# Attention kernel: work for head pairs that do not exist taken out of both ends of the loop, and the shared layer placed among the steps of the last batch's router

### Which function is being tuned?

```python
def _L0_attn_a_ref(x, w_q, w_k, w_v, w_u, b_u):
    q = (x @ w_q).reshape(bs, n, h, hd)
    k = (x @ w_k).reshape(bs, n, h, hd)
    v = (x @ w_v).reshape(bs, n, h, hd)
    ...
    dot = jnp.einsum('bqhd,bkhd->bhqk', q, k)
    causal = jnp.tril(jnp.ones((n, n), dtype=bool))
    dot = jnp.where(causal, dot, jnp.asarray(-jnp.inf, dtype=dot.dtype))
    att = jax.nn.softmax(dot, axis=-1)
    out = jnp.einsum('bhqk,bkhd->bqhd', att, v).reshape(bs, n, h * hd)
    return out @ w_u + b_u

def _L0_ffn_ref(hidden_states, router_weight, expert_bias, w1, w2, sw1, sw2):
    logits = x @ router_weight.T
    scores = jax.nn.sigmoid(logits)
    _, top_idx = jax.lax.top_k(scores + expert_bias[None, :], K)
    ...
    y = jnp.einsum('ecf,efh->ech', hmid, w2).reshape(E * CAP, h)
    ...
    out = jnp.zeros((t, h), x.dtype).at[token_of].add(y_pair)
    shared = jax.nn.gelu(x @ sw1.T, approximate=True) @ sw2.T
    return (out + shared).reshape(b, s, h)

x = L0_attn_a_x
x = x + _L0_attn_a_ref(_layernorm(x, axis=-1), ...)
x = x + _L0_ffn_ref(_layernorm(x, axis=-1), ...)
...
```

### Which lines change?

In the first pair, the turns of probabilities in step 0, the value sums of steps 0 and 1, the output projections, and the turning, widening and use of the inverse row sums are left out, on every engine that takes part, and so are the memsets and the one product that put zeros where they read. In the last pair the q, k and v fills, their copies, roundings and splits are left out. Semaphores are raised at the start by what the missing steps would have added, and a function counts the fills that are done. Behind the loop the shared layer's first products no longer come after the router's logits but between the turning of `y`, the turning of `x`, the logits and the mask; ScalarE's queue is ordered alike; and the slot product moves from behind the shared layer to ahead of its last group.

```diff
@@ -545,10 +545,17 @@
         FILLS = [("q", 0, "act"), ("q", 1, "act"), ("k", 0, "dve"), ("k", 1, "act"),
                  ("y", 0, "dve"), ("y", 1, "dve"), ("v", 0, "act"), ("v", 1, "act")]
         FIRST = [f for f in FILLS if f[0] != "y"]
-        A_PAIR = sum(f[2] == "act" for f in FILLS)
-        D_PAIR = sum(f[2] == "dve" for f in FILLS)
-        A_FIRST = sum(f[2] == "act" for f in FIRST)
-        D_FIRST = sum(f[2] == "dve" for f in FIRST)
+
+        def filled(pair, i):
+            return pair >= 1 if FILLS[i][0] == "y" else pair < NP - 1
+
+        def fills_done(pair, n, eng=None):
+            first = sum(eng in (None, f[2]) for f in FIRST)
+            return first + sum(filled(p, i) and eng in (None, FILLS[i][2])
+                               for p in range(pair + 1) for i in range(BT if p < pair else n))
+
+        def fill_copied(pair, kind, eng):
+            return fills_done(pair, max(n + 1 for n in range(BT) if FILLS[n][0] == kind), eng)
 
         FREE = [S[h][:, GC:] for h in range(2)]
         LAST = [G[:, :], O[:, :]]
...
                 return eng_copy(Q2[OWN[h], par, h, :], QT[OWN[h], :])
             return eng_copy(KH[(OWN if n == 1 else OTHER)[h], par, h, :], KT[OWN[h], :])
 
-        def g_before(fills, n, eng):
-            return sum(f[2] == eng for f in fills[:n])
-
-        def copied(fills, kind, who):
-
-            return g_before(fills, max(n + 1 for n in range(len(fills)) if fills[n][0] == kind), who)
-
+        def first_copied(kind, eng):
+            return sum(f[2] == eng for f in FIRST[:max(n + 1 for n in range(len(FIRST)) if FIRST[n][0] == kind)])
 
         PART_ACT = [2, 4, 6]
         PART_DVE = [3, 4, 5]
...
@@ -581,6 +583,7 @@
+        M7 = len(blocks_of(BT - 1))
...
@@ -607,11 +610,6 @@
 
             @block.gpsimd
             def _(pool):
-                nc.gpsimd.memset(probs[:, :, 1, :], 0.0)
-                nc.gpsimd.memset(V[:, 1, :, :], 0.0)
-                nc.gpsimd.memset(OT[:, :], 0.0)
-                nc.gpsimd.memset(PT[:, :, 0, :], 0.0)
-                nc.gpsimd.memset(rowsum[:, 1, :, :], 1.0)
...
@@ -630,7 +628,7 @@
                 for u in range(2):
 
                     nxt = 2 * ((j + 1) % 4) + u
-                    sp.wait_ge(proj_ready, len(FIRST) + (2 * j + u) * BT)
+                    sp.wait_ge(proj_ready, fills_done(2 * j + u, 0))
...
@@ -642,10 +640,10 @@
                     if n >= PAIRS and n % PAIRS == 7:
                         route.sp_store_w(sp, n // PAIRS - 1)
             sp.wait_ge(scores_ready, 2 * BT * NP)
-            sp.wait_ge(k_split, 4 * (NP + 1))
-            sp.wait_ge(q_split, 2 * (NP + 1))
-            sp.wait_ge(part_act, 3 * (NP + 1))
-            sp.wait_ge(part_dve, 3 * (NP + 1))
+            sp.wait_ge(k_split, 4 * NP)
+            sp.wait_ge(q_split, 2 * NP)
+            sp.wait_ge(part_act, 3 * NP)
+            sp.wait_ge(part_dve, 3 * NP)
             for h in range(2):
                 sp.dma_start(keylow[h * E:(h + 1) * E, :], keyrow_in[:, 0:T // 2]).then_inc(w_loaded, 16)
             for c in range(B):
...
@@ -681,17 +679,17 @@
 
         @block.tensor
         def _(pe):
-            pe.sem_inc(run_turned, ONE)
-            pe.sem_inc(summed, ONE)
+            pe.sem_inc(run_turned, ONE + 2 * M7)
+            pe.sem_inc(summed, ONE + 2)
+            pe.sem_inc(rinv_turned, 2)
             pe.wait_ge(pair_loaded[0], 16)
             pe.wait_ge(cst_loaded, 32)
             for n, (kind, half, _) in enumerate(FIRST):
-                pe.wait_ge(g_act, g_before(FIRST, n, "act"))
-                pe.wait_ge(g_dve, g_before(FIRST, n, "dve"))
+                pe.wait_ge(g_act, sum(f[2] == "act" for f in FIRST[:n]))
+                pe.wait_ge(g_dve, sum(f[2] == "dve" for f in FIRST[:n]))
                 pair_fill(kind, half, 0, 0, 0)
             pe.wait_ge(cst_cast, 2)
 
-            nc.tensor.matmul(O[:, :], OT[:, 0:P], OT[:, 0:GC], start=True, stop=True)
             def scores(j, u, i, h):
                 s = 2 * BT * j + BT * u + i
                 if i == 0:
...
@@ -742,7 +740,10 @@
                 last.then_inc(summed, 1)
 
             def turn_y(b, banks):
-                pe.wait_ge(g_dve, D_FIRST + (b + 1) * PAIRS * D_PAIR + (g_before(FILLS, 6, "dve") if b < B - 1 else 2))
+                if b < B - 1:
+                    pe.wait_ge(g_dve, fills_done((b + 1) * PAIRS, 6, "dve"))
+                else:
+                    pe.wait_ge(g_dve, fills_done(NP - 1, BT, "dve") + 2)
                 for h in range(2):
                     for k in range(GT):
...
@@ -805,22 +806,26 @@
                         kind, half, _ = FILLS[i]
                         if i == 0:
                             pe.wait_ge(pair_loaded[1 - u], 16 * (j + 1) if u == 0 else 16 * (j + 2))
-                        pe.wait_ge(g_act, A_FIRST + (2 * j + u) * A_PAIR + g_before(FILLS, i, "act"))
-                        pe.wait_ge(g_dve, D_FIRST + (2 * j + u) * D_PAIR + g_before(FILLS, i, "dve"))
-                        if kind == "y":
-                            pe.wait_ge(ot_scaled, 2 * (2 * j + u) + 1 + half)
-                            pe.wait_ge(wu_loaded[1 - u], 16 * (j + 1))
-                        n = (2 * (j % 4) + 1 if u == 0 else 2 * ((j + 1) % 4)) if kind == "v" else 0
-                        pair_fill(kind, half, 1 - u, n, (2 * j + u + 1) // PAIRS % B)
-                        if i == 2:
+                        if filled(2 * j + u, i):
+                            pe.wait_ge(g_act, fills_done(2 * j + u, i, "act"))
+                            pe.wait_ge(g_dve, fills_done(2 * j + u, i, "dve"))
+                            if kind == "y":
+                                pe.wait_ge(ot_scaled, 2 * (2 * j + u) + 1 + half)
+                                pe.wait_ge(wu_loaded[1 - u], 16 * (j + 1))
+                            n = (2 * (j % 4) + 1 if u == 0 else 2 * ((j + 1) % 4)) if kind == "v" else 0
+                            pair_fill(kind, half, 1 - u, n, (2 * j + u + 1) // PAIRS)
+                        if i == 2 and j + u:
                             route_banks_read(pe, 2 * j + u)
                             turn_rinv(2 * j + u, 0)
-                        turn(j, u, i, 0)
+                        if j + u + i:
+                            turn(j, u, i, 0)
                         scores(j, u, i, 1)
-                        if i == 2:
+                        if i == 2 and j + u:
                             turn_rinv(2 * j + u, 1)
-                        sum_values(j, u, i)
-                        turn(j, u, i, 1)
+                        if j + u or i >= 2:
+                            sum_values(j, u, i)
+                        if j + u + i:
+                            turn(j, u, i, 1)
                         if i == 0:
                             route_products(pe, 2 * j + u)
 
...
@@ -834,32 +839,35 @@
             pe.wait_ge(wu_loaded[1], 16 * (J + 1))
             for half in range(2):
                 pe.wait_ge(ot_scaled, 2 * NP + 1 + half)
-                pe.wait_ge(g_act, A_FIRST + NP * A_PAIR)
-                pe.wait_ge(g_dve, D_FIRST + NP * D_PAIR + half)
+                pe.wait_ge(g_act, fills_done(NP - 1, BT, "act"))
+                pe.wait_ge(g_dve, fills_done(NP - 1, BT, "dve") + half)
                 pair_fill("y", half, 1, PAIRS - 1, 0)
 
-            pe.wait_ge(o_copied, 2 * NP + 1)
             pe.wait_ge(route_loaded, 16 * 6)
-            turn_y(B - 1, LAST)
-            pe.wait_ge(x_added, 2 * B)
-            route.pe_turn_x(pe, B - 1, LAST)
-            route.pe_logits(pe, B - 1, LAST[0])
             pe.wait_ge(exp_ready, EXP0 + 2 * BT * NP)
             pe.wait_ge(ot_scaled, 2 * NP + 2)
             pe.wait_ge(pt_dve, ONE + NP * EV_PAIR + ev_count(-1))
             pe.wait_ge(pt_act, ONE + NP * EV_PAIR + ev_count(-1))
             shared_first(0)
+            pe.wait_ge(o_copied, 2 * NP + 1)
+            turn_y(B - 1, LAST)
             shared_first(1)
             shared_second(0)
             shared_first(2)
+            pe.wait_ge(x_added, 2 * B)
+            route.pe_turn_x(pe, B - 1, LAST)
             shared_second(1)
+            route.pe_logits(pe, B - 1, LAST[0])
+            shared_first(3)
+            shared_second(2)
             route.pe_turn_mask(pe, B - 1, LAST[1])
-            for q in range(2, NG):
+            for q in range(3, NG):
+                if q == NG - 1:
+                    pe.wait_ge(route.scored, B)
+                    route.pe_slots(pe, LAST[0])
                 if q + 1 < NG:
                     shared_first(q + 1)
                 shared_second(q)
-            pe.wait_ge(route.scored, B)
-            route.pe_slots(pe, LAST[0])
 
         def empty_act(kind, half, par):
...
@@ -873,7 +881,8 @@
         @block.scalar
         def _(act):
             act.sem_inc(exp_ready, EXP0)
-            act.sem_inc(pt_act, ONE)
+            act.sem_inc(pt_act, ONE + M7)
+            act.sem_inc(o_copied, 1)
```

(71 more changed lines are left out.)

### What does the profiler show before the change?

The page is one execution under the profiler, slowest core; times in us unless marked ns, Lnnn a source line. Parts: engine busy times, 40 slices in busy tenths (PEclk is TensorE's granted clock), DMA queues, the critical chain, the costliest instruction groups (busy, mean ns, idle before and its releaser), DMA issues. The chain is left out here.

```text
span 1763.8 us, 34044 instructions
## 1 busy us (share of the span) xinstructions
PE 1609.9 (91%) x12558; PEld 1245.4 (71%) x12558; DVE 1184.4 (67%) x2430; ACT 906.9 (51%) x1953; POOL 656.8 (37%) x393
## 2 busy tenths in 40 slices
PE   4799999999999999999999999999887997658799
PEld 2577777777777777777777777777665775546677
DVE  4466776667667866766776776777644685568567
ACT  2466666666665666666666666666531202123110
POOL 1633445334444433544433454333337002042700
PEclk8899999999999999999999999999988998958899
DMA  3000000000000000000000000000412000030201
GB/s 88 1 11 6 6 6 6 11 6 6 18 6 6 16 6 6 6 18 6 10 12 6 6 6 18 10 6 12 107 32 54 1 1 10 1 97 6 54 5 44
DMA packets 49535, 32.25 MB, mean 18 GB/s; under 512 B 11616, under 2 KB 48224, under 8 KB 49120
## 3 DMA queue, kind: packets, MB, share of 16 engines
q1 hardware_dynamic: 47072, 25.37, 5.4%
q0 software_dynamic: 2304, 4.72, 1.1%
HBM read 21.69 MB, written 8.39 MB: 17 GB/s over the span
## 5 line engine op out<-in xcount | busy, mean ns | idle before, releaser
L936 ACT ACTIVATE probs<-S,negmax 128x640 f32<-128x640 f32 (+7 forms) x512 | 379.7, 742 | 359.7 <-DVE negmax L1105 355.7
L1105 DVE TENSOR_REDUCE negmax<-S 128x1 f32<-128x640 f32 (+7 forms) x512 | 386.3, 755 | 247.0 <-PE S L709 226.5
L706 PE MATMUL S<-wide 128*128 128x512 f32 (+3 forms) x1536 | 400.0, 368 | 16.4 <-POOL wide L1173 11.5
L726 PEld LDWEIGHTS TP<-ident,probs 128*128 128x128 f32 x2320 | 255.6, 141 | 157.2 <-issue 93.4
L726 PE MATMUL TP<-ident,probs 128*128 128x128 f32 x2320 | 354.9, 280 | 12.3 <-ACT PT L903 8.3
L1173 POOL TENSOR_TENSOR wide<-KT,wide 64x1024 fp32r<-64x1024 f32 x132 | 321.5, 2436 | 109.1 <-ACT wide L886 93.0
L739 PE MATMUL O<-PT,V 128*64 128x128 f32 x4668 | 311.6, 278 | 0.0
L1166 POOL TENSOR_TENSOR wide<-QT,wide 64x1024 fp32r<-64x1024 f32 x66 | 156.5, 2372 | 357.1 <-ACT wide L886 328.2
L1036 DVE COPY PT<-TP 128x512 f32<-128x512 f32 (+3 forms) x386 | 203.0, 554 | 128.5 <-PE TP L726 126.4
L706 PEld LDWEIGHTS S<-wide 128*128 128x128 f32 x1536 | 252.6, 191 | 46.3 <-issue 22.7
L739 PEld LDWEIGHTS O<-PT,V 128*64 128x64 f32 x4668 | 249.5, 136 | 20.4 <-issue 5.5
(11 more groups left out here) (246 smaller groups left out, 1976.4 us busy)
## 6 DMA issues: line engine op xcount, KB each, us to landing
wqk<-wqk_in SPq DMA_DIRECT2D x34, 128.0 KB, 2.1
table<-xn_f SPq DMA_DIRECT2D x8, 512.0 KB, 3.5
w<-w_in SPq DMA_DIRECT2D x8, 512.0 KB, 8.2
wu<-wu_in SPq DMA_DIRECT2D x33, 64.0 KB, 2.1
X<-x_in SPq DMA_DIRECT2D x4, 512.0 KB, 6.2
table<-weights_f SPq DMA_DIRECT2D x8, 256.0 KB, 2.6
out<-X SPq DMA_DIRECT2D x8, 256.0 KB, 2.3
keylow<-keyrow_in SPq DMA_DIRECT2D x2, 512.0 KB, 6.0
```

What stands on the lines that cost most here:

```text
L706: nc.tensor.matmul(S[h][:, a * P:b * P], Q2[:, u, h, i * P:(i + 1) * P], part[:, u, h, a * P:b * P], start=part is KH, stop=part is KL and ...
L726: last = nc.tensor.transpose(TP[n % 2][:, (k - a) * P:(k - a + 1) * P], probs[:, h, pi % 2, k * P:(k + 1) * P], ident[:, :])
L936: nc.scalar.activation(probs[:, h, i % 2, 0:w], S[h][:, 0:w], ACT.Exp, bias=negmax[:, i % 2, h:h + 1], accum_out=rowsum[:, u, i, h:h + 1]) ...
L1105: nc.vector.tensor_reduce(out=negmax[:, i % 2, h:h + 1], in_=S[h][:, 0:(i + 1) * P], op=ALU.max, axis=AX.X, negate=True).then_inc(max_read ...
```

### How fast was the old version?

| what | value |
|---|---|
| time, median of 3 (lowest to highest) | 1770.92 us (1765.73 to 1770.97) |
| time of the profiled execution, its span | 1765.99 us, 1763.8 us |
| TensorE (PE) busy | 1609.9 us, 91% of the span |
| VectorE (DVE), ScalarE (ACT), GpSimd (POOL) busy | 1184.4, 906.9, 656.8 us |
| mean granted TensorE clock | 0.959 of full speed |

### What happened to the run time?

About level: a run takes 0.41% less time than it did.

The changed kernel takes 1761.75 us, the median of 5 runs (1761.34 to 1763.18), against 1770.81 us of the kernel before (median of 5, 1765.73 to 1770.97). The ratio is 0.9959, with a 95% interval of 0.9945 to 0.9972: 7.3 us faster, between 5.0 and 9.7 us. The profiled execution took 1761.38 us with a span of 1759.2 us; that of the kernel before was one of its shortest.

A forecast was written before the change was run, and what follows sets the result against it. TensorE's queue was taken to bound the loop, a chain of waits through the last batch's router what follows. 6.5 + 6 + 3 = 15.5 us off a median of 1770.9 gave 1755 us, range 1747 to 1762.

The forecast's parts named there:

- 6.5 from the first pair: First pair of the head-pair loop: leaving out a non-existing pair's work gains 6.5 of 8.4 us of TensorE work.
- 6 from the last: Last pair of the loop: six vanished fills of a next pair, about 1.1 us each, 6.6 us, counted as 6.
- 3 from the router behind the loop: Behind the loop: reordering moves the block's end by 3 us, not 6, GpSimd's last addition now following the last shared product.
- Work taken from TensorE's queue shortens a pair nearly by its own length: Loop over head pairs: TensorE is busy almost without a gap, so removed work counts nearly in full; no separate size.
- they do not set the pace: Last pair: ScalarE, VectorE and GpSimd lose their share of the fills, claimed not to set the pace; no gain counted.
- The 8.4 us: First pair, TensorE work removed: value sums 1.8 and 2.0, turns 1.2, output projections 2.2, inverse-sum turns 1.2 us.
- both takers, the clock and the chain: First pair: softmax chain and lower granted clock, TensorE idling before the second head's scores, take some back: 6.5 of 8.4 left.
- Its mechanism: Behind the loop: last shared product follows the slot product, then GpSimd's last addition; before, VectorE's slot lists ended last. 3 us.
- not 2 us: Router behind the loop: with shared products ahead, the mask is turned perhaps 2 us earlier despite a later square root.

### Why the change gained half of the forecast

The forecast was 15.5 us: 6.5 from the first pair, 6 from the last and 3 from the router behind the loop. The kernel became 7.3 us faster (5.0 to 9.7), from a median of 1770.81 to 1761.75 us. **Main cause: more than half of the work taken out of the last pair was not on the path, and in the first pair half clock took back 2.4 us.** TensorE's queue showed almost no gap, and the forecast took it as the limit, but many of its products stood in waits for the softmax chain. With the six fills of the last pair put back on TensorE alone, 6.6 us of products, that pair became only 2.38 us longer (36.14 against 33.76 us). By the traces the first pair gave 3.3 us, the last 2.9 and the router 1.9.

**"Work taken from TensorE's queue shortens a pair nearly by its own length": this step failed.** The second head's scores of a step stand in TensorE's queue behind the turn of the first head's probabilities. That turn waits for ScalarE to have copied the previous ones, which stands behind the exponential, the maximum and the scores of the step before. In part of the steps this round trip is about as long as TensorE's work. In the step before the last, scores of the first head to scores of the second took 2.59 us with a fill of 1.11 us in between, 2.46 us without it, and 2.48 us with the fill alone put back: TensorE looks busy without a gap because the fill stands in the gap. It is not so in every step. Put back alone, the six fills lengthened this distance by 0.00, 0.21, 0.91, 0.70, 0.02 and 0.64 us, so three counted for more than half of their length and the others for little or nothing. That the chain is a real limit is shown from its other end: with VectorE's maximum cut to 128 columns and TensorE's work unchanged, the last pair fell from 33.76 to 32.37 us and an ordinary pair from 36.72 to 36.11 us. Of the last pair's 1.39 us, 0.66 and 0.28 us lie in its last two steps and 0.42 us behind them, and nothing in the third and fourth, where the fills had counted.

**The last pair, put at 6 us, gave 2.88 us** (36.64 to 33.76 us in the traces). TensorE's fills are 2.38 us of it. The remaining 0.5 us came with the copies, roundings and splits of the other engines, of which the forecast said that they do not set the pace.

**The first pair, put at 6.5 of 8.4 us, gave 3.27 us in the trace**, and with its work put back the kernel took 1764.89 us, 3.1 us more by the medians and 1.8 us by the ratios to the kernel before. The 8.4 us was itself a low count: the turns of the probabilities are sixteen, eight for each head, and took 1.37 and 1.09 us in the trace before, not 1.2 us together. The first eight were worth nothing, for they stood in the wait for GpSimd's split: from the first head's scores to the second's it was 5.01 us with them and 4.99 us without. The forecast named both takers, the clock and the chain, and gave them too little, 1.9 us together. *The clock:* the granted clock was 0.50 (1.2 GHz) until 64.0 us, where the kernel before had the full 2.4 GHz from 55.4 us. Taking the turns out of the wait goes with this in every trace: the two kernels that had them were at full clock from 55.4 and about 57.2 us, the four without them and without products in their place from 63.4 to 64.0 us. With products of no use keeping TensorE at work, the stretch from the second head's first scores to the end of the pair fell from 35.32 to 32.95 us, so the clock took back 2.4 us, and 1.8 to 1.9 us in the three other traces of this first pair. *The chain:* with the maximum narrower as well the stretch fell to 31.11 us; 1.5 us of this last fall is the chain, the rest the clock. Half clock had begun long before, at 25 to 28 us, in all but one of the traces.

**The router: put at 3 us, in the profiled executions 1.90 us, by the medians 2.5 us, by the ratios 1.6 us.** Its mechanism was right as far as the order goes: the slot product runs before the last shared group, and GpSimd's last addition then ends the block (1315.34, behind the slot lists at 1312.25). The mask was turned 3.85 us earlier in the stage, not 2 us. A part of that is not in the forecast: with shared products ahead of them the router's logits ran at full clock and took 1.90 us, in all six traces of this order, where they had taken 3.68 us at half clock after a wait of 6.25 us for the normalised `x` (3.67 us in the other trace of the old order). With the old order alone put back the kernel took 1764.23 us against 1761.75 us. Two waits ate some of the gain. ScalarE's copy of the third shared group waited 8.28 us for GpSimd, whose additions stand behind the router's weights in its queue, and TensorE then waited 2.36 us for the GELU. No run took these waits out, so their price is not known.

**What the clock does by chance.** After the start of the expert stage TensorE stood at half clock for about 15.5 us in the profiled execution of the kernel before and for about 20.5 us in that of the changed one, in the same code. The fourth comparison of that stage came 15.84 us after its start in both, and the fifth 2.36 us later in the one and 4.02 us later in the other. Of the 6.8 us by which the stage started earlier, 4.7 us were left some 25 us into it. The new order is not what does it: with the old order put back it was 4.02 us too, and the kernel with products of no use and the narrow maximum, which has the new order, had the short distance again (2.35 us). The five other traces of kernels with all or most of the change lie between 3.74 and 4.02 us; whether the rest of the change makes the long distance more frequent is not known, with one trace of each kernel. The Trainium skill, "TensorE: Matmul & The Clock Gate", Part 1: The HAM clock gate, says that the monitor which grants the clock looks at recent activity in a rhythm that does not start with the kernel, so the same kernel runs a different number of products at half clock from run to run. The traces fit this, with 15.5 against 20.5 us in the same code, but show only that the time at half clock differs, not why. So one pair of traces gave 4.6 us as the difference of two spans (1763.8 and 1759.2) where the medians lie 9.1 us apart; the ratio's 7.3 us lies between them.

What each part is worth in the total is known only roughly. Put back alone, the first pair's work cost 3.1 us by the medians and 1.8 us by the ratios, the router's old order 2.5 and 1.6 us, and the last pair's fills on TensorE alone 1.4 us by both. These add up to about 7 or 4.8 us, without the 0.5 us of the other engines; the change itself measured 9.1 and 7.3 us. Each of these ratios has an interval of some 2 us either way, so the sums do not contradict the measured 5.0 to 9.7 us, and no part comes near the 6 us that the forecast gave to each of the two pairs.

### What carries over to other kernels?

An engine that is busy in every slice is not thereby the limit: look whether the product to be removed stands between a wait and its release, by the distance of the same two instructions with and without it, here 2.59 against 2.46 us for a product of 1.11 us, but 2.00 against 1.09 us for one of 1.08 us a few steps earlier. So do this in every kind of step and not in one. Work that fills a wait is worth nothing when removed, and where it kept TensorE at its full clock, removing it costs: 1.8 to 2.4 us in the first pair here. The reverse holds too: work moved into a wait behind the loop brought the full clock to the router's logits (1.90 instead of 3.68 us). A difference of some microseconds is read from fixed stages of several traces, since one stage of the same code took 55.75 to 58.28 us.

### What was not expected of the hardware?

In the changed kernel's first pair TensorE had waited 11.80 us, worked for 2.6 us and waited another 2.38 us, and the granted clock then stayed at 0.50 through the next 6 us of full work. And the clock at the head differs between executions: the first scores came at 48.16 us in one kernel, whose trace shows a granted clock of 1.00 from 20 to 45 us, and at 52.35 to 53.78 us in the seven others, all of which show about 0.50 from 30 to 40 us; up to these scores the code is the same but for memsets and products that nobody waits for. Two of these kernels have the very same code up to there, and their first scores came at 48.16 and 53.78 us.
